# Scores and turns of two heads taken together in every second slot of a decoder layer's attention

## The chip, the cores and the metric

The kernel runs on one core of one Trainium2 chip. The metric is the device time of one execution in microseconds (us); of several runs the median is given. Five engines work side by side, each on its own list of instructions in order: PE (TensorE; PEld are its weight loads), DVE (VectorE), ACT (ScalarE), POOL (GpSimd) and SP (SyncE, which here only issues DMAs). They wait for each other by semaphores.

## The reference

One decoder layer on 8 sequences of 224 tokens with 512 features: self-attention with 16 heads of 32 features and a fixed bias on the scores, cross-attention to a context with a causal mask, and a mixture of 8 experts, two of them per token. After each part the input is added and a layer norm is taken. All in float32.

```python
Q, K, V = split(x @ Wq.T + bq), split(x @ Wk.T + bk), split(x @ Wv.T + bv)   # 16 heads of 32
scores = Q @ K.T / sqrt(32) + prior_lambda * gaussian_mask                    # 224 x 224 a head
x = layernorm(x + (softmax(scores) @ V) @ Wo.T + bo)
q, k, v = x @ Wq2.T, ctx @ Wk2.T, ctx @ Wv2.T
scores = where(causal, -inf, q @ k.T / sqrt(32))
x = layernorm(x + (softmax(scores) @ v) @ Wout.T + b_out)
x = layernorm(x + sum over the two best experts of gate * (x @ We.T + be))
```

## The kernel before

The attention is cut into 16 steps `i`: steps 0 to 7 are the self-attention of the 8 sequences, steps 8 to 15 the cross-attention. A step is cut into 16 slots `n`, one for each head; step 15 has 21 slots, to empty the pipeline. Each head passes through this chain, and each link is on another engine:

- PE, `pe_scores` (L508): two matmuls write the scores of head n into `score_bank[n % 2]`. It waits for `biased` of head n - 2, which frees that bank.
- DVE, `dve_bias_max` (L801): adds the bias, keeps the row maximum, writes `probs[n % 4]`, signals `biased`. It waits for the head's scores and for the turn of head n - 4.
- ACT, `act_exp` (L714): the exponential and its row sums.
- DVE, `dve_recip` (L818; in cross steps also `dve_keep_sum`, L810), then POOL, `pool_norm` (L906 self, L903 cross): the division; it signals `normed`.
- PE, `pe_turn_probs` (L520): transposes the head's probabilities into `turn_bank[n % 2]`, four matmuls in self steps and three in cross steps. It waits for `normed` of the head and for the copy of head n - 2, which frees the bank.
- DVE (L728) or, for every fourth head, ACT (L726), `copy_turned`: copies the turned block into `probs_t`.
- PE, `pe_values` (L542): for a group of four heads, probabilities times values, in every fourth slot.

The loop over n is written out on each engine, and the order inside a slot is the order of the code. PE's list is made in `pe_step` (L586). In slot n it takes the scores of head n + 1, the turn of head n - 3 (`LT`), in every fourth slot a value group, and then `pieces[n]`: matmuls of other work that fill the slot (L423, and L454 for source turns). These are, in order, the turns of the next step's inputs (`x` and in cross steps `c`, halves 0 and 1, in slots 0 to 2, table `TURN_SLOTS`), the output projection of the step before last (`o`, slots 2 to 4, 23 matmuls in slots 2 and 3), and the next step's query, key and value projections (`p`, `v`). A source half is split into two planes by ACT (L615) and then DVE (L621), which frees the bank, and the `o` pieces in banks 0 and 1 wait for halves 0 and 1 of `x` (`x_lo`).

On DVE, slot n holds, in this order: `dve_bias_max` of head n, the copy of head n - 4, the reciprocal of head n - 1, and then what is due of the splits, row sums and layer norm (`leaves_at(end, n - 1)`, so the split of the source half of slot 0 stands at the end of DVE's slot 1). On ACT, slot 10 holds the copy of the value projection's first half (`act_values`, L735) and then `act_norm_rows` (L753), ahead of the exponential of head 11 and the copy of head 7.

In step 7 the weights of the cross-attention, and in step 14 those of two experts, are split into planes by ACT, DVE and POOL beside the heads (`JOBS_AT`). After step 15 the rows are routed to experts, multiplied tile by tile, gathered and normalised (from 647 us on); the change does not touch that part.

Of the kernel before, what the change touches and what calls it, by code (L numbers as in the profile page):

```python
# [30 lines left out]
H, HD = 16, 32  # L31
# [21 lines left out]
LT, LC, LV = 3, 4, 5  # L53
# [109 lines left out]
def schedule(nxt, with_output):  # L163
    slots, end = fill_slots(nxt, with_output) if nxt else last_fill_slots()
    assert not nxt or end[("p", 3)] == H - 1
    return slots, end
# [17 lines left out]
def decoder_layer(nc, a, out):  # L184
    with ExitStack() as ctx:  # L185
        def sb(name, shape, dt=F32, stack=ctx):
            return stack.enter_context(nc.sbuf_tensor(name, shape, dt))
# [110 lines left out]
        before = sb("before", [P, P], BF16, moe)  # L298
# [63 lines left out]
        def head(i, n):  # L362

            return i * H + n + 1

        def copies(i, n):


            if n < 0:
                i, n = i - 1, n + H  # L370
            if n % 4 == 3:
                return copied_act, i * (H // 4) + n // 4 + 1
            return copied_dve, i * (H - H // 4) + n - n // 4 + 1
# [13 lines left out]
        def key_tiles(kind, qt):  # L387

            return qt + 1 if cross(kind) else NT

        def turned_at(kind, qt, kt):

            if cross(kind) and kt == 1:
                return S
            return kt * S + qt * T
# [102 lines left out]
        def pe_scores(pe, i, kind, n):  # L498
            unit, slot = divmod(n, 8)
            c, j = divmod(slot, HC)  # L500
            st, o = stacks[unit], c * S
            if slot == 0:
                pe.wait_ge(stacked[unit], i * 16 * STACK_DMAS + 16 * STACK_DMAS)
            if not (isinstance(i, int) and i == 0 and n < 2):
                pe.wait_ge(biased, head(i, n - 2))
            for qt in range(NT):
                w = key_tiles(kind, qt) * T
                last = nc.tensor.matmul(score_bank[n % 2][0:T, qt * S:qt * S + w],  # L508
                                        st[:, j, 0, o + qt * T:o + qt * T + T], st[:, j, 1, o:o + w],
                                        start=True, stop=True)  # L510
            last.then_inc(scored, 1)

        def pe_turn_probs(pe, i, kind, n):
            pe.wait_ge(normed, head(i, n))
            if not (isinstance(i, int) and i == 0 and n < 2):
                pe.wait_ge(*copies(i, n - 2))
            for qt in range(NT):
                for kt in range(key_tiles(kind, qt)):
                    o = turned_at(kind, qt, kt)
                    last = nc.tensor.transpose(turn_bank[n % 2][0:T, o:o + T],  # L520
                                               probs[:, n % P_RING, qt, kt * T:kt * T + T], ident[0:T, 0:T])
            last.then_inc(turned, 1)
# [5 lines left out]
        def pe_values(pe, i, kind, g):  # L528

            unit, c = divmod(g, 2)  # L530
            if c == 0 and not (isinstance(i, int) and i == 0):
                pe.wait_ge(att_lo, i * 2 + unit - 1)
            if c == 0:
                pe.wait_ge(v_placed[unit], i * 16 + 16)
            pe.wait_ge(*copies(i, 4 * g + 2))
            pe.wait_ge(*copies(i, 4 * g + 3))
            for kt in range(NT):
                q0 = T if cross(kind) and kt == 1 else 0
                o = turned_at(kind, q0 // T, kt)
                for j in range(HC):  # L540
                    n = HC * g + j
                    last = nc.tensor.matmul(value_bank[unit][HD * j:HD * j + HD, c * S + q0:c * S + S],  # L542
                                            values[:, kt, n * HD:n * HD + HD], probs_t[:, n % T_RING, o:o + S - q0],
                                            start=kt == 0, stop=kt == NT - 1)
            last.then_inc(pv_done, 1)
# [21 lines left out]
        def pe_piece(pe, i, kinds, piece):  # L567

            before2, before, _, nxt = kinds
            what, f, m = piece  # L570
            if what in ("c", "x"):
                pe_turn_source(pe, i + 1, nxt, what, f)
            elif what == "p":
                pe_projection_piece(pe, i + 1, nxt, f, m)
            elif what == "v":
                pe_value_piece(pe, i + 1, nxt, f, m)
            elif what == "o":
                pe_output_piece(pe, i - 2, before2, f, m, (x_lo, i * 2 + 3) if nxt else (qk_lo, i * 4 + 3))
            elif what == "O":
                pe_output_piece(pe, i - 1, before, f, m, (m_lo, EARLY - 1))  # L580
            elif what == "t":
                pe_turn_tile(pe, f)
            elif what == "l":
                pe_logits(pe, f)

        def pe_step(pe, i, kinds):  # L586
            before2, before, kind, nxt = kinds
            pieces, _ = schedule(nxt, before2)
            for n in range(H if nxt else DRAIN):

                if n < H - 1:
                    pe_scores(pe, i, kind, n + 1)
                elif nxt:
                    pe_scores(pe, i + 1, nxt, 0)
                if n - LT < 0:
                    if before:
                        pe_turn_probs(pe, i - 1, before, n - LT + H)
                elif n - LT < H:
                    pe_turn_probs(pe, i, kind, n - LT)
                if (n - LV) % VGROUP == VGROUP - 1:  # L600
                    if n - LV >= 0:
                        pe_values(pe, i, kind, (n - LV) // VGROUP)
                    elif before:
                        pe_values(pe, i - 1, before, (n - LV + H) // VGROUP)
                if n < H:
                    for piece in pieces[n]:
                        pe_piece(pe, i, kinds, piece)
                if n == H + 1:
                    pe_turn_logits(pe, 0)
# [551 lines left out]
        def pe_turn_logits(pe, group):  # L1161

            pe.wait_ge(logits_copied, 2 * group + 2)
            lo, hi = GROUPS[group]
            for t in range(lo, hi):
                last = nc.tensor.transpose(proj_bank[0][:, (t - lo) * NE:(t - lo) * NE + NE],
                                           logits_t[:, t * P:t * P + P], ident[0:NE, 0:NE])
            last.then_inc(logits_turned, 1)
# [514 lines left out]
```

## Time and profile before

| | before |
|---|---|
| median of 3 runs | 898.9 us (889.31 to 899.75) |
| the profiled execution, its own time | 893.98 us |
| its span, first to last instruction | 892.2 us |
| PE busy | 749.6 us (84%) |
| DVE busy | 555.2 us (62%) |
| ACT busy | 488.3 us (55%) |
| POOL busy | 389.4 us (44%) |
| mean granted clock of TensorE | 0.924 of 2.4 GHz |

The share of a whole span is a mean over stages with different limits: the attention's 16 steps take from 34 to 647 us, and what follows has other limits. A step is read best in the order of time, one engine at a time. In a row of the timeline the first number is the start in us from the span's start, the second the length of the merged row; "[0.48 <-DVE src_c L621]" says that the engine stood idle for 0.48 us just before and which instruction ended that. The end of a PE row is modelled, so PE's pace is read from start to start.

### The profile page before, as it was taken

The page shows a single profiled execution, that of the slowest core. Times are in us where ns is not written, and L with a number is a line of the kernel's source. Part 1 is how long each engine was busy: PE and PEld are TensorE (multiplying, and loading weights), DVE is VectorE, ACT ScalarE, POOL GpSimd, SP SyncE. Part 2 cuts the span into 40 slices and gives each one's busy share as a digit, 9 for nine tenths or more (in the row PEclk, how much of TensorE's full clock was granted, in tenths as well). Part 3 has the DMA queues.
Part 4 walks back from the last instruction along what each step waited for, and adds up shares of the span by engine and source line. Part 5 has one row for each costly group of instructions (what it writes and reads, how often), then busy time and mean ns, then how long its engine had stood idle before and what let it go on. Part 6 is the DMA issues. An engine that isn't in the chain of part 4 may idle for free. (4 is left out here: it accounts for less than half of the span.)

```text
span 892.2 us, 19659 instructions
## 1 busy us (share of the span) xinstructions
PE 749.6 (84%) x5662; PEld 619.9 (69%) x5663; DVE 555.2 (62%) x2198; ACT 488.3 (55%) x1518; POOL 389.4 (44%) x562
## 2 busy tenths in 40 slices
PE   4799999999999989999999999988973379999400
PEld 4588888888888878887888878767541158888300
DVE  4356786776867767777777778657758432212186
ACT  5466767667676766656666566566536023333113
POOL 0065645535455374645636456394615700000371
PEclk9889999999999999999999999989996579999755
DMA  7584565764658775475764756647248545556476
GB/s 216 140 223 121 144 190 125 194 169 122 185 128 227 197 200 147 99 168 134 174 146 108 165 136 158 189 104 197 66 137 329 200 125 162 165 163 168 126 220 213
DMA packets 76931, 146.71 MB, mean 164 GB/s; under 512 B 13667, under 2 KB 38723, under 8 KB 75619
## 3 DMA queue, kind: packets, MB, share of 16 engines
q1 hardware_dynamic: 67346, 122.08, 52.3%
q0 software_dynamic: 4480, 14.68, 5.0%
q10 hardware_dynamic: 5040, 9.18, 2.7%
q8 instruction: 30, 0.49, 0.3%
q14 instruction: 35, 0.28, 0.1%
HBM read 65.37 MB, written 36.24 MB: 114 GB/s over the span
## 5 line engine op out<-in xcount | busy, mean ns | idle before, releaser
L714 ACT ACTIVATE probs<-probs,neg_max 112x224 f32<-112x224 f32 (+1 forms) x512 | 229.2, 450 | 65.3 <-DVE neg_max L801 64.1
L906 POOL TENSOR_TENSOR probs<-probs,recip 112x448 f32<-112x448 f32 x128 | 118.8, 933 | 161.0 <-DVE recip L818 161.0
L801 DVE CUSTOM_DVE_ANT_0 probs<-score_bank,late_bias 112x224 f32<-112x224 f32 (+1 forms) x384 | 126.3, 366 | 85.3 <-PE turn_bank L520 83.3
L903 POOL TENSOR_TENSOR probs<-probs,recip 112x112 f32<-112x112 f32 (+1 forms) x256 | 113.2, 466 | 134.6 <-DVE recip L818 134.6
L423 PE MATMUL proj_bank<-src_x,weights 128*128 128x224 f32 x1152 | 153.7, 286 | 7.2 <-DVE weights L693 4.2
L423 PEld LDWEIGHTS proj_bank<-src_x,weights 128*128 128x128 f32 x1152 | 141.7, 199 | 9.4 <-issue 5.6
L520 PE MATMUL turn_bank<-ident,probs 112*112 112x112 f32 x896 | 130.6, 262 | 10.1 <-DVE probs_t L728 3.5
L728 DVE COPY probs_t<-turn_bank 112x448 f32<-112x448 f32 (+1 forms) x192 | 107.3, 559 | 1.4 <-PE turn_bank L520 1.3
L423 PE MATMUL proj_bank<-experts,xt 128*128 x420 | 106.6, 404 | 0.7 <-DVE xt L1472 0.7
L520 PEld LDWEIGHTS turn_bank<-ident,probs 112*112 112x112 f32 x896 | 93.4, 134 | 14.9 <-issue 6.0
L508 PE MATMUL score_bank<-stack 96*112 96x224 f32 (+1 forms) x512 | 98.8, 275 | 5.1 <-DVE neg_max L801 5.0
L423 PE MATMUL proj_bank<-weights,attended 128*112 128x512 f32 x384 | 102.1, 405 | 0.5
L714 ACT ACTIVATION_READ_ACCUMULATOR probs<-probs,neg_max 112x1 f32 x512 | 97.0, 190 | 0.0
L508 PEld LDWEIGHTS score_bank<-stack 96*112 96x112 f32 x512 | 82.9, 180 | 18.2 <-DVE neg_max L801 5.5
L423 PEld LDWEIGHTS proj_bank<-experts,xt 128*128 128x128 f32 x420 | 77.6, 191 | 16.4 <-issue 1.0
L1338 POOL DMA_INDIRECT gathered<-product_rows,place x28 | 28.6, 1020 | 132.0 <-DMA product_rows<-y_out 123.8
L423 PEld LDWEIGHTS proj_bank<-weights,attended 128*112 128x112 f32 x384 | 63.6, 175 | 25.6 <-issue 5.1
L1472 DVE TENSOR_TENSOR xt<-turn_bank,xt 128x512 fp32r<-128x512 f32 x35 | 24.2, 691 | 88.5 <-ACT xt L1294 88.5
L423 PE MATMUL proj_bank<-weights,src_x 128*112 128x512 f32 x192 | 55.8, 418 | 2.6 <-DVE qk L622 2.6
L542 PE MATMUL value_bank<-probs_t,values 112*32 112x224 f32 (+1 forms) x1024 | 56.3, 338 | 0.6 <-ACT probs_t L726 0.6
L423 PE MATMUL proj_bank<-weights,src_c 128*112 128x512 f32 x192 | 56.0, 413 | 0.8 <-DVE qk L621 0.8
L801 DVE CUSTOM_DVE_ANT_0 probs<-score_bank,mask_bias 112x112 f32<-112x112 f32 (+1 forms) x128 | 37.1, 325 | 26.7 <-PE turn_bank L520 26.6
(131 smaller groups left out, 1105.6 us busy)
## 6 DMA issues: line engine op xcount, KB each, us to landing
stack<-qk SPq DMA_DIRECT2D x384, 112.0 KB, 2.3
sorted_rows<-in_x SPq DMA_DIRECT2D x7, 1280.0 KB, 6.9
rows_x<-sorted_rows SPq DMA_DIRECT2D x35, 256.0 KB, 3.1
product_rows<-y_out ACTq DMA_DIRECT2D x35, 256.0 KB, 3.4
raw_expert<-in_experts SPq DMA_DIRECT2D x8, 1024.0 KB, 9.5
values<-values_next SPq DMA_DIRECT2D x32, 224.0 KB, 3.5
x_rows<-rows SPq DMA_DIRECT2D x15, 448.0 KB, 3.4
nat_x<-in_x SPq DMA_DIRECT2D x8, 448.0 KB, 4.1
```

The costliest lines, as they stand in the source:

```text
L423: last = nc.tensor.matmul(ps, lhs, rhs, start=first, stop=end)
L508: last = nc.tensor.matmul(score_bank[n % 2][0:T, qt * S:qt * S + w], st[:, j, 0, o + qt * T:o + qt * T + T], st[:, j, 1, o:o + w], start=T ...
L520: last = nc.tensor.transpose(turn_bank[n % 2][0:T, o:o + T], probs[:, n % P_RING, qt, kt * T:kt * T + T], ident[0:T, 0:T])
L542: last = nc.tensor.matmul(value_bank[unit][HD * j:HD * j + HD, c * S + q0:c * S + S], values[:, kt, n * HD:n * HD + HD], probs_t[:, n % T_ ...
L714: last = nc.scalar.activation(probs[:, r, qt, 0:w], probs[:, r, qt, 0:w], ACT.Exp, bias=neg_max[:, r, qt:qt + 1], scale=-1.0, accum_out=ro ...
L728: nc.vector.tensor_copy(probs_t[:, n % T_RING, 0:w], turn_bank[n % 2][0:T, 0:w]).then_inc(copied_dve, 1)
L801: last = nc.vector.tensor_tensor_reduce(probs[:, r, qt, 0:w], score_bank[n % 2][0:T, qt * S:qt * S + w], bias[:, qt, 0:w], -SCALE, -MASKED ...
L903: last = nc.gpsimd.tensor_tensor(probs[:, r, qt, 0:w], probs[:, r, qt, 0:w], recip[:, r, qt:qt + 1].broadcast_to((T, w)), ALU.mult)
L906: last = nc.gpsimd.tensor_tensor(probs[:, r], probs[:, r], recip[:, r, :].rearrange("p (a b) -> p a b", b=1).broadcast_to((T, NT, S)), ALU ...
L1338: nc.gpsimd.indirect_dma_start(gathered[:, t, k, :], None, products_dram[:, :], bass.IndirectOffsetOnAxis(ap=place[:, at:at + 1], axis=0)) ...
L1472: nc.vector.tensor_tensor(xt[:, s, 1, :, :], turn_bank[s][:, :].rearrange("p (c n) -> p c n", c=KC), xt[:, s, 0, :, :], ALU.subtract).then ...
```

## The change

In even slots PE now takes the scores of heads n + 1 and n + 2 and then the turns of heads n - 3 and n - 2, and in odd slots neither. Value groups and pieces keep their slots, and so stand behind the two heads' work. Scores and turns of the heads with even numbers are so issued a slot earlier than before, those with odd numbers in the same slot. The waits are those of before. Nothing changes on the other engines, and the number of instructions stays the same.

```diff
             for n in range(H if nxt else DRAIN):
 
-                if n < H - 1:
-                    pe_scores(pe, i, kind, n + 1)
-                elif nxt:
-                    pe_scores(pe, i + 1, nxt, 0)
-                if n - LT < 0:
-                    if before:
-                        pe_turn_probs(pe, i - 1, before, n - LT + H)
-                elif n - LT < H:
-                    pe_turn_probs(pe, i, kind, n - LT)
+                if n % 2 == 0:
+
+                    for m in (n + 1, n + 2):
+                        if m < H:
+                            pe_scores(pe, i, kind, m)
+                        elif nxt and m == H:
+                            pe_scores(pe, i + 1, nxt, 0)
+                    for m in (n - LT, n - LT + 1):
+                        if m < 0:
+                            if before:
+                                pe_turn_probs(pe, i - 1, before, m + H)
+                        elif m < H:
+                            pe_turn_probs(pe, i, kind, m)
                 if (n - LV) % VGROUP == VGROUP - 1:
```

PE in the loop over self steps, before, from the source turn of slot 0 to the start of slot 2's output pieces (score_bank0 holds the scores of even heads, score_bank1 of odd ones; proj_bank0 and proj_bank1 take the halves 0 and 1 of the next input):

```order
L454 MATMUL proj_bank0<-ident,nat_x 128x112 x4
L505 REGISTER_ALU
L508 MATMUL score_bank0<-stack0 112x224 x2
L514 REGISTER_ALU
L516 REGISTER_ALU
L520 MATMUL turn_bank0<-ident,probs 112x112 x4
L454 MATMUL proj_bank1<-ident,nat_x 128x112 x4
L505 REGISTER_ALU
L508 MATMUL score_bank1<-stack0 112x224 x2
L516 REGISTER_ALU
L520 MATMUL turn_bank1<-ident,probs 112x112 x4
L554 ISA
```

The same place in the changed kernel:

```order
L454 MATMUL proj_bank0<-ident,nat_x 128x112 x4
L454 MATMUL proj_bank1<-ident,nat_x 128x112 x4
L505 REGISTER_ALU
L508 MATMUL score_bank1<-stack0 112x224 x2
L505 REGISTER_ALU
L508 MATMUL score_bank0<-stack0 112x224 x2
L516 REGISTER_ALU
L520 MATMUL turn_bank1<-ident,probs 112x112 x4
L516 REGISTER_ALU
L520 MATMUL turn_bank0<-ident,probs 112x112 x4
L554 ISA
```

The scores of head 2 and the turn of head 14 of the step before went ahead of both source turns (they stand before the first row now), and the scores of head 4 and the turn of head 0, which stood in slot 3 behind twelve output pieces, now stand ahead of all 23.

DVE at the same place, before and after alike, from the bias of head 1 (slot 1) to the bias of head 2 (slot 2):

```order
L801 ISA probs,neg_max<-score_bank1,late_bias 112x224
L801 ISA neg_max 112x1
L801 ISA probs,neg_max<-score_bank1,late_bias 112x224
L801 ISA neg_max 112x1
L721 REGISTER_ALU
L728 COPY probs_t<-turn_bank1 112x448
L818 RECIPROCAL recip<-row_sum 112x2
L633 ISA
L621 TENSOR_TENSOR src_x<-proj_bank0,src_x 128x448
L795 REGISTER_ALU
L378 ISA
L801 ISA probs,neg_max<-score_bank0,late_bias 112x224
```

The bias of head 2 stands behind the split of source half 0 (L621); nothing moved here.

PE in the same loop at slots 11 and 12, before, from the pieces of slot 11 to the pieces of slot 12 (`proj_bank1<-weights2,src_x` is the value projection's second half, the turn in turn_bank1 is that of head 9):

```order
L423 MATMUL proj_bank1<-weights2,src_x 112x512 x7
L505 REGISTER_ALU
L508 MATMUL score_bank1<-stack1 112x224 x2
L516 REGISTER_ALU
L520 MATMUL turn_bank1<-ident,probs 112x112 x4
L542 MATMUL value_bank0<-probs_t,values 32x224 x8
L423 MATMUL proj_bank1<-weights2,src_x 112x512
```

The changed kernel from the pieces of slots 10 and 11 on:

```order
L423 MATMUL proj_bank1<-weights2,src_x 112x512 x11
L505 REGISTER_ALU
L508 MATMUL score_bank1<-stack1 112x224 x2
L505 REGISTER_ALU
L508 MATMUL score_bank0<-stack1 112x224 x2
L516 REGISTER_ALU
L520 MATMUL turn_bank1<-ident,probs 112x112 x4
L516 REGISTER_ALU
L520 MATMUL turn_bank0<-ident,probs 112x112 x4
L542 MATMUL value_bank0<-probs_t,values 32x224 x8
L423 MATMUL proj_bank1<-weights2,src_x 112x512
```

The pieces of slots 10 and 11 stand together behind the heads of slot 10, so the first value half, the three pieces just ahead of these, ends one head's work later than before, and head 10's turn stands ahead of the value group.

## Rows read from the trace of the kernel before

**Rows 1.** The page's first line.

```profile
span 892.2 us, 19659 instructions
```

**Rows 2.** Windows: start:end, length, busy us of each engine, PEclk; steps 2-6, then 9-13.

```profile
109.62:295.96 186.34, 185.27 (x1562) 156.00 (x1561) 133.27 (x561) 127.51 (x430) 92.78 (x106) 1.00 0.61 162
375.92:559.28 183.36, 178.71 (x1522) 152.19 (x1521) 138.71 (x620) 115.60 (x410) 98.48 (x196) 1.00 0.61 145
```

**Rows 3.** Timeline of PE, start of self step 6: start, length, line, operation, names, count.

```profile
258.68 0.37 PE L508 MATMUL score_bank<-stack 96*112 96x224 f32 x2
...
259.36 0.96 PE L542 MATMUL value_bank<-probs_t,values 112*32 112x224 f32 x16
260.26 0.60 PE L454 MATMUL proj_bank<-ident,nat_x 112*128 112x112 f32 x4
...
260.91 0.55 PE L520 MATMUL turn_bank<-ident,probs 112*112 112x112 f32 x4
261.30 0.55 PE L454 MATMUL proj_bank<-ident,nat_x 112*128 112x112 f32 x4
261.61 0.44 PE L508 MATMUL score_bank<-stack 96*112 96x224 f32 x2
...
265.52 0.37 PE L508 MATMUL score_bank<-stack 96*112 96x224 f32 x2
265.73 0.55 PE L520 MATMUL turn_bank<-ident,probs 112*112 112x112 f32 x4
266.05 2.78 PE L423 MATMUL proj_bank<-weights,attended 128*112 128x512 f32 x11
268.67 0.37 PE L508 MATMUL score_bank<-stack 96*112 96x224 f32 x2
```

**Rows 4.** Timeline of DVE, and one row of ACT, same stretch.

```profile
260.42 0.38 DVE L801 CUSTOM_DVE_ANT_0 probs<-score_bank,late_bias 112x224 f32<-112x224 f32 x1
261.04 0.62 DVE L728 COPY probs_t<-turn_bank 112x448 f32<-112x448 f32 x1
261.65 0.60 DVE L621 TENSOR_TENSOR src_x<-proj_bank,src_x 128x448 fp32r<-128x448 f32 x1
262.17 0.38 DVE L801 CUSTOM_DVE_ANT_0 probs<-score_bank,late_bias 112x224 f32<-112x224 f32 x1
...
260.90 0.54 ACT L615 ACTIVATE src_x<-proj_bank 128x448 fp32r<-128x448 f32 x1 [0.31 <-PE proj_bank L454]
```

**Rows 5.** Timeline of PE and ACT, slots 10 to 12 of the same step.

```profile
282.08 0.38 PE L508 MATMUL score_bank<-stack 96*112 96x224 f32 x2
...
286.52 0.36 PE L508 MATMUL score_bank<-stack 96*112 96x224 f32 x2
287.08 0.57 PE L520 MATMUL turn_bank<-ident,probs 112*112 112x112 f32 x4 [0.19 <-ACT probs_t L726]
...
283.57 0.60 ACT L735 ACTIVATE values_next<-proj_bank 112x512 f32<-112x512 f32 x1 [1.11 <-PE proj_bank L423]
...
286.41 0.52 ACT L726 ACTIVATE probs_t<-turn_bank 112x448 f32<-112x448 f32 x1
```

**Rows 6.** Timeline of PE and POOL, slots 14 and 15 of step 7.

```profile
333.93 0.59 PE L520 MATMUL turn_bank<-ident,probs 112*112 112x112 f32 x4 [1.78 <-POOL probs L906]
...
335.07 2.72 POOL L906 TENSOR_TENSOR probs<-probs,recip 112x448 f32<-112x448 f32 x3
```

**Rows 7.** Timeline of PE in step 1; windows behind this wait and that of Rows 6.

```profile
79.91 2.48 PE L423 MATMUL proj_bank<-src_x,weights 128*128 128x224 f32 x14 [1.61 <-DVE src_x L621]
...
80.90:84.20 3.30, 3.30 (x19) 3.30 (x18) 0.66 (x5) 1.07 (x5) 0.66 (x1) 0.50 0.83 183
...
333.90:336.10 2.20, 2.17 (x20) 2.17 (x21) 0.85 (x6) 0.64 (x2) 2.20 (x3) 1.00 0.00 0
```

**Rows 8.** Timeline of PE, second source turn of cross step 10.

```profile
415.88 0.60 PE L454 MATMUL proj_bank<-ident,nat_x 112*128 112x112 f32 x4 [0.41 <-DVE src_c L621]
```

**Rows 9.** Timeline of PE, slots 10 and 11 of step 15.

```profile
627.55 1.61 PE L423 MATMUL proj_bank<-weights,attended 128*112 128x512 f32 x6
...
630.84 0.47 PE L520 MATMUL turn_bank<-ident,probs 112*112 112x112 f32 x3 [1.48 <-DVE probs_t L728]
```

## The prediction

> **What bounds the kernel now.** I read the page first, for its span [rows 1], then the windows, one for a run of like steps, and then the timeline of one self step, engine by engine. The windows say who sets the pace. In steps 2 to 6 PE is busy for 185.27 of 186.34 us, at the full clock; in steps 9 to 13 for 178.71 of 183.36 us [rows 2]. DVE, next in line, is busy for 133 and 139 us. So PE bounds the attention, and the order of its list costs next to nothing as it stands: in five self steps 1.07 us could be won in all, in five cross steps 4.65. No wait that the change takes away can be worth more than that there. What the change can do is add waits, so the question is what stands behind each wait of PE in the new order.
>
> **What the change asks of the others.** Before, PE in slot n needed the bias of head n - 1 (for the scores of n + 1), and the norm of head n - 3. Now PE in an even slot also needs the bias of head n (for the scores of n + 2), the norm of head n - 2 and the copy of head n - 4, which DVE makes in its own slot n. DVE so has to be a whole slot further at the start of an even slot than it had to be, and what stands behind is the work of two slots. In most slots it is that far, as the scores it needs also come a slot earlier. I worked each of the eight pairs through with the lengths of the timeline, and three places don't fit.
>
> **Place 1, slot 2 of self steps 2 to 6.** Times run from the scores of head 1 (258.68 us) [rows 3]. Before, the source turn of half 0 starts at 1.58. One head's scores and turn take 0.53 (265.52 to 266.05), and now a second head's stand ahead of it, so it starts at 2.11. ACT takes it up 0.64 after its start (260.26 to 260.90) and needs 0.54 [rows 3, 4]: 3.29. DVE's split follows some 0.07 later and takes 0.52 (261.65 to 262.17): 3.88. Only behind that split stands the bias of head 2, 0.62 long as that of head 1 (260.42 to 261.04), with 0.08 for its last read: 4.58. So the scores of head 4 start at about 4.65, where PE is ready for them at 3.13, 0.2 after those of head 3 (261.61, that is 2.93): a wait of some 1.5 us, with the turns of heads 15 and 0 and all 23 output pieces behind it. Before, these scores stood in slot 3, at 6.84, behind twelve pieces that covered the whole chain. After the wait come 0.21 for the scores, 0.39 and 0.32 for two turns, and 23 pieces at 0.238 (11 of them from 266.05 to 268.67): slot 4 starts at 11.05, instead of 9.99 (268.67). That is less than the wait, since the first pieces used to wait for the splits too, and now find them done. Loss 1.06 a step, five steps: **5.3 us**. Steps 0 and 1 have no output pieces; there the pieces wait for both splits anyway, as they do now [rows 7], and I take nothing. In cross steps the context's halves are turned first, and PE already waits for their splits [rows 8]; worked in the same way, slot 4 starts within 0.1 of where it did. Nothing there.
>
> **Place 2, slot 12.** The turn of head 9 waits for ACT's copy of head 7, which stands behind the copy of the first value half and the rows' norm. From slot 10 (282.08), that value copy starts after 1.49, and the copy of head 7 ends after 4.85 (286.41 + 0.52); the turn starts at 5.00, where 4.65 would do (slot 12 at 4.44, plus 0.21) [rows 5]. Now the first value half ends a head's work, 0.53, later, as slot 10 begins with two heads: the copy ends at 5.38, the turn starts at 5.53. The turn's place is 4.44 plus the scores of two heads at 0.21, 4.86. The wait grows from 0.35 to 0.67: 0.32 a step, in steps 2 to 6 and 8 to 13, **3.5 us**.
>
> **Place 3, where POOL is late: steps 7 and 14.** POOL splits weights and clears a mask between the norms, and in slot 14 of step 7 PE waits 1.78 us for a norm [rows 6]. The next norm ends near 336.0 (a third of the row at 335.07). Before, a slot of pieces, about 1.9, lay between the turns that need them. Now the second turn stands directly behind the first, and two slots of pieces behind both; 0.3 of that slot's time PE would have waited anyway. I take 1.5, and the same in step 14: **3.0 us**, with bounds 0 and 3.8.
>
> **The last step.** In slot 11 of step 15 a turn waits 1.48 us for a copy; six output pieces of slot 10, 1.45 us from 627.55 to the next scores, run before it and will now stand behind it [rows 9]: **1.5 us**, from 0 to 3.
>
> **The pairing itself.** The same matmuls run. A turn group takes 0.32 us before pieces (265.73 to 266.05), but 0.39 before other transposes (260.91 to 261.30) [rows 3]; with two groups in a row one of each pair moves from the first kind to the second, 0.07. Against it, one step from scores to turns is saved, and I see no price for that in a row. 128 pairs: 0 to 9 us. I take half, **4.5 us**.
>
> **The clock.** After a wait of 1.61 us in step 1, PE ran at 1.2 GHz (0.50) for the 3.3 us that follow; after one of 1.78 us in step 7 it stayed at 2.4 GHz (1.00) [rows 7]. The new wait of place 1 is as long as these two, five times. One in two gives 2.5 falls, and each costs half of 3.4 us: **4.3 us**, with bounds 0 and 8.5. On this the Trainium skill, page "TensorE: Matmul & The Clock Gate", section "HAM oscillation — how this bites in real kernels", says that waits that recur between bursts of matmuls can throttle the array anew in every turn of a loop. By that all five would fall, 8.5 us; the first of the two waits agrees with it, the second does not.
>
> **The sum.** 5.3 + 3.5 + 3.0 + 1.5 + 4.5 + 4.3 = 22.1 us. The profiled execution took 893.98 us (a span of 892.2 [rows 1] and 1.8 around it), which lies between the lowest run, 889.31, and the median, 898.9. So 916 us.
>
> **The rivals.**
>
> *The waits are absorbed; about 900 us.* A late slot may be caught up by pieces that now find their inputs done, as in place 1, where a wait of 1.5 costs 1.06. If place 1 costs half, place 2 nothing and the pairing nothing, 2.7 + 3.0 remain, 900 us. Against it: PE is busy for over 97% of these steps [rows 2], so nothing is there to catch up with. A change that does nothing at all, 894 to 899, falls in here.
>
> *The clock falls each time; about 925 us.* All five waits of place 1 are followed by the slow clock, and pairing costs its full 0.07: 22.1 + 4.2 + 4.5 = 31 us. For it, step 1; against it, step 7 [rows 7].
>
> *Faster; about 878 us.* PE's long waits sit in steps 7, 14 and 15 (1.78, 1.48 [rows 6, 9]), and scores that come a slot earlier let DVE start a slot earlier on even heads, which could pull the norms ahead and end these waits. It decides if the late norms come from late scores. They come from POOL's own list: three norms follow one another without a gap in the row at 335.07 [rows 6]. To save 18 us it would need every wait of PE in steps 2 to 13 (1.07 + 4.65, and what step 7 has) and those of the last two steps, with no new one.
>
> **How the numbers follow.** What can be told from no change here is about 2%, 18 us. Chances: the sum as worked out 0.50; absorbed 0.26; the clock each time 0.19; faster 0.05. The first lies at 22 with bounds of its own from 12 (places 1 to 3 and nothing else) to 30, so about 0.36 of its 0.50 is over 18 us. Slower 0.55, same 0.40, faster 0.05. The range reaches from the absorbed case, 898, to all upper bounds together, 5.3 + 3.5 + 3.8 + 3 + 9 + 8.5 = 33 us, and a few runs' spread: 932.
>
> **What would show it.** In the profile after: a row of PE scores in slot 2 of self steps with an idle of about 1.5 us, ended by DVE's L801, and a self step of some 38.7 us instead of 37.3; turns in slot 12 with an idle that ACT's L726 ended, twice as long as before; slots 14 of step 7 with two turns in a row, both behind POOL; windows with a granted clock under 1.00 between 110 and 560 us. The prediction is wrong if the scores' wait in slot 2 is missing (then DVE's order hides more than I think), or if steps grow where I put nothing, above all in cross steps.

## The result, and the profile after

The changed kernel takes 914.76 us (median of 4 runs, 911.0 to 917.45), the kernel before on the same chip 895.66 us: a ratio of 1.0205, 95% interval 1.0174 to 1.0237. It is slower beyond the spread, by about 2%. The forecast was 916 us. The profiled execution after is the longest of the four, 917.45 us, 23.5 us over the profiled one of before.

The first line of the page after, and the windows of steps 2 to 6 and 9 to 13 (columns as in [rows 2]):

```profile
span 915.6 us, 19659 instructions
...
113.51:306.95 193.44, 184.27 (x1563) 156.21 (x1562) 132.86 (x561) 126.90 (x430) 92.67 (x105) 1.00 0.59 156
393.12:579.19 186.07, 180.08 (x1520) 152.04 (x1520) 139.09 (x620) 114.67 (x411) 98.73 (x196) 1.00 0.60 143
```

Against [rows 2], the five self steps take 193.44 instead of 186.34 us, with PE busy for 184.27 instead of 185.27: the steps are 7.1 us longer, and PE's idle time in them went from 1.07 to 9.17 us. The granted clock is 1.00 in both stretches, as before. What PE waited for in steps 2 to 6, before and then after, stands in the view of waits (us in total, times, longest):

```profile
PE turn_bank L520 <- ACT probs_t L726: 0.4, 2, 0.2
```

```profile
PE score_bank L508 <- DVE neg_max L805: 6.6, 5, 1.3
PE turn_bank L520 <- ACT probs_t L730: 1.4, 3, 0.5
PE turn_bank L520 <- POOL probs L910: 1.1, 2, 0.6
```

**Place 1.** The timeline of step 6 after, PE, then ACT and DVE, which answers to [rows 3, 4] (the step starts at 268.21 us; lines behind the edit are 4 higher, so L801 is now L805, and L621 is L625):

```profile
268.21 0.58 PE L508 MATMUL score_bank<-stack 96*112 96x224 f32 x4
...
272.90 0.46 PE L508 MATMUL score_bank<-stack 96*112 96x224 f32 x2 [1.32 <-DVE neg_max L805]
...
273.90 5.58 PE L423 MATMUL proj_bank<-weights,attended 128*112 128x512 f32 x23
...
279.32 0.58 PE L508 MATMUL score_bank<-stack 96*112 96x224 f32 x4
```

```profile
271.03 0.54 ACT L619 ACTIVATE src_x<-proj_bank 128x448 fp32r<-128x448 f32 x1 [0.91 <-PE proj_bank L454]
...
271.61 0.62 DVE L625 TENSOR_TENSOR src_x<-proj_bank,src_x 128x448 fp32r<-128x448 f32 x1 [0.34 <-ACT src_x L619]
...
272.15 0.38 DVE L805 CUSTOM_DVE_ANT_0 probs<-score_bank,late_bias 112x224 f32<-112x224 f32 x1
272.76 0.62 DVE L732 COPY probs_t<-turn_bank 112x448 f32<-112x448 f32 x1
```

The scores of head 4 wait 1.32 us for the bias of head 2, which stands behind the split (271.61) on DVE. Slot 4 starts at 279.32 - 268.21 = 11.11 us of the step, where it started at 9.99.

**Place 2.** PE, POOL and ACT in slot 12 of the same step, which answers to [rows 5]:

```profile
297.14 0.58 PE L508 MATMUL score_bank<-stack 96*112 96x224 f32 x4
...
298.30 0.95 PE L520 MATMUL turn_bank<-ident,probs 112*112 112x112 f32 x8 [0.57 <-POOL probs L910]
...
295.28 1.51 ACT L757 ACTIVATE rows<-rows,neg_mean_rstd,rstd 112x512 f32<-112x512 f32 x2
...
297.62 0.53 ACT L730 ACTIVATE probs_t<-turn_bank 112x448 f32<-112x448 f32 x1
```

The wait is 0.57 instead of 0.19 us. ACT's copy ends at 298.15, just ahead of the turns at 298.30; POOL, which the view names, ends a norm at nearly the same time.

**The other steps.** A step is counted from the start of its head 1's scores to that of the next step's. From the starts of these rows:

| step | 0 | 1 | 2 | 3 | 4 | 5 | 6 | 7 | 8 | 9 | 10 | 11 | 12 | 13 | 14 |
|---|---|---|---|---|---|---|---|---|---|---|---|---|---|---|---|
| before | 40.42 | 35.09 | 37.33 | 37.25 | 37.22 | 37.25 | 37.29 | 42.58 | 37.37 | 36.78 | 36.68 | 36.61 | 36.66 | 36.63 | 45.38 |
| after | 41.33 | 38.97 | 38.70 | 38.69 | 38.65 | 38.67 | 38.73 | 45.20 | 37.97 | 37.30 | 36.99 | 37.27 | 37.27 | 37.27 | 47.14 |

Step 0 starts 0.9 us earlier and so ends where it did. In step 15 the last output piece starts 51.56 us behind the start, before 49.10; what follows takes 2.3 us longer.

Three waits stand in slot 6 of steps 1, 7 and 14, where the prediction had none. PE in step 1, with the ACT row behind it (first fence), and then PE and ACT in steps 7 and 14:

```profile
87.08 0.78 ACT L620 ACTIVATE qk<-proj_bank,qkv_bias 128x224 fp32r<-128x224 f32 x2 [4.66 <-DMA stack<-qk]
...
90.09 0.72 PE L508 MATMUL score_bank<-stack 96*112 96x224 f32 x2 [2.52 <-DVE neg_max L805]
```

```profile
325.08 0.46 PE L508 MATMUL score_bank<-stack 96*112 96x224 f32 x2 [1.31 <-DMA stack<-qk]
...
592.86 0.63 ACT L692 ACTIVATE experts<-raw_expert 128x512 fp32r<-128x512 f32 x1 [6.29 <-DMA raw_expert<-in_experts]
...
595.09 0.71 PE L520 MATMUL turn_bank<-ident,probs 112*112 112x112 f32 x3 [2.76 <-DVE probs_t L732]
```

Behind all three stands the landing of a DMA: a stack's ahead of ACT's split in step 1 (the exponentials stand behind it, and DVE behind them), a stack's for the scores of head 8 in step 7 (asked for in slot 6 now, in slot 7 before), an expert's weights ahead of ACT's exponentials in step 14. PE used to have a slot of pieces more to do until then. In step 1 PE's clock is at half behind the wait:

```profile
90.10:96.80 6.70, 6.11 (x24) 5.25 (x25) 4.40 (x20) 4.51 (x17) 2.80 (x3) 0.50 0.43 166
```

### The profile page after: what moved, and what is told of

It is laid out like the page before. It is cut to its first block and busy times, and to the rows that moved or that the text cites. A ratio compares the mean times of both kernels' runs of the same rounds, so it can differ in the third digit from the quotient of the medians.

```text
span 915.6 us, 19659 instructions
## 1 busy us (share of the span) xinstructions
PE 755.7 (83%) x5662; PEld 624.3 (68%) x5663; DVE 554.4 (61%) x2198; ACT 486.7 (53%) x1518; POOL 390.2 (43%) x562
## 5 line engine op out<-in xcount | busy, mean ns | idle before, releaser
L805 DVE CUSTOM_DVE_ANT_0 probs<-score_bank,late_bias 112x224 f32<-112x224 f32 (+1 forms) x384 | 125.6, 364 | 55.7 <-PE turn_bank L520 54.5
L423 PE MATMUL proj_bank<-src_x,weights 128*128 128x224 f32 x1152 | 145.1, 284 | 5.5 <-DVE weights L697 5.5
L520 PE MATMUL turn_bank<-ident,probs 112*112 112x112 f32 x896 | 112.6, 264 | 14.1 <-DVE probs_t L732 4.1
L520 PEld LDWEIGHTS turn_bank<-ident,probs 112*112 112x112 f32 x896 | 90.6, 135 | 19.8 <-issue 7.3
L508 PE MATMUL score_bank<-stack 96*112 96x224 f32 (+1 forms) x512 | 81.3, 276 | 23.5 <-DVE neg_max L805 22.1
L423 PE MATMUL proj_bank<-weights,attended 128*112 128x512 f32 x384 | 99.1, 408 | 0.1
L508 PEld LDWEIGHTS score_bank<-stack 96*112 96x112 f32 x512 | 69.1, 179 | 33.2 <-DVE neg_max L805 21.7
L423 PEld LDWEIGHTS proj_bank<-weights,attended 128*112 128x112 f32 x384 | 66.8, 178 | 25.4 <-issue 4.9
L814 DVE TENSOR_SCALAR row_sum<-row_sum 112x2 f32<-112x2 f32 x128 | 43.1, 337 | 18.2 <-ACT probs L718 18.1
L423 PE MATMUL proj_bank<-weights,src_x 128*112 128x512 f32 x192 | 51.6, 409 | 1.4 <-DVE qk L626 1.4
L423 PE MATMUL proj_bank<-src_c,weights 128*128 128x224 f32 x384 | 52.6, 289 | 0.0
```

What stands on the lines that cost most here:

```text
L423: last = nc.tensor.matmul(ps, lhs, rhs, start=first, stop=end)
L520: last = nc.tensor.transpose(turn_bank[n % 2][0:T, o:o + T], probs[:, n % P_RING, qt, kt * T:kt * T + T], ident[0:T, 0:T])
L805: last = nc.vector.tensor_tensor_reduce(probs[:, r, qt, 0:w], score_bank[n % 2][0:T, qt * S:qt * S + w], bias[:, qt, 0:w], -SCALE, -MASKED ...
L814: nc.vector.tensor_scalar(row_sum[:, r, :], row_sum[:, r, :], 0.5, None, ALU.max).then_inc(sum_kept, 1)
```

## The experiments

All but e2 and e9 to e11 alter which slots take pairs, by this edit of the changed kernel, with another condition in each:

```diff
-                if n % 2 == 0:
-                    for m in (n + 1, n + 2):
...
-                    for m in (n - LT, n - LT + 1):
...
+                heads = (0,) if CONDITION else (0, 1) if n % 2 == 0 else ()
+                for m in [n + 1 + d for d in heads]:
...
+                for m in [n - LT + d for d in heads]:
```

Where the condition holds, a slot takes one head as before the change. The whole times of one kernel differ by 3 us and more, as much as one place is worth, so a place is read from the length of its steps, which repeat within 0.1 us in steps 2 to 6 and 9 to 13. A ratio is always to the kernel before on the same chip, and stands against the 1.0205 of the change.

**e1: place 1 undone.**

```diff
+ CONDITION: before2 and not cross(nxt or kind) and n < 4
```

> In self steps 2 to 6, slots 0 to 3 take one head each again; all else stays as in the changed kernel. Theory (the loss of a self step sits in one wait, that of head 4's scores for DVE's bias of head 2, behind the split of source half 0): the wait of 1.3 us in slot 2 goes, slot 4 starts 1.1 us earlier, each of these five steps takes 37.6 instead of 38.7 us, and the time falls by 5.6 us from 914.8 to about 909. Rival (two heads in a row cost something in every pair): two pairs of eight are gone, a quarter of the 1.4 us a step, so 38.35 us a step and a time of about 913.

Measured: 912.04 us, ratio 1.019 (1.0121 to 1.026). Steps 2 to 6 take 37.63, 37.54, 37.57, 37.58 and 37.63 us, and slot 4 of step 6 starts at 9.99, as before. That is the theory's 37.6 a step. The ratio fell by 0.0015, 1.3 us, with an interval far wider than that; in the profiled run step 14 took 48.16 us, 1.0 more than after.

**e2: ACT's norm behind the copy of head 7.**

```diff
-                if before2 and n == end[("o", 3)] + 6:
+                if before2 and n == end[("o", 3)] + 7:
                     act_norm_rows(act, i - 2)
```

> The changed kernel with ACT's norm of the finished rows one slot later, behind the copy of head 7 instead of ahead of it. Theory (slot 12 loses what the turn of head 9 waits for that copy): the growth of slot 12, 0.37 us in self steps and about 0.65 in cross steps, goes, and with it what the kernel before lost there too (0.2 to 0.35), so 0.4 to 0.9 us in each of eleven steps: 5 to 10 us, a time of 905 to 910. Rival (the next wait stands right behind: POOL's norm of head 10, which PE now also wants in slot 12): in self steps POOL ends that wait at nearly the same moment, and no more than 0.1 us a step comes back there; about 911 or more.

Measured: 913.67 us, ratio 1.0189 (1.0149 to 1.0229). Slots 12 and 13 of step 6 take 4.69 us (after 5.03, before 4.65), those of step 12 4.42 (after 4.79, before 4.12). The eleven steps are 3.2 us shorter together. In self steps 0.20 to 0.34 of the 0.37 us came back, in cross steps 0.36 to 0.49 of 0.60 to 0.68, but nothing in step 10: the norm is the larger part of the cause, not all of it, and the 5 us expected at least did not come back. The turns of step 6 in this kernel show what is next:

```profile
297.77 0.55 PE L520 MATMUL turn_bank<-ident,probs 112*112 112x112 f32 x4
...
298.52 0.59 PE L520 MATMUL turn_bank<-ident,probs 112*112 112x112 f32 x4 [0.20 <-POOL probs L910]
```

Head 9's turn no longer waits, head 10's does, for POOL: the rival named the engine that is next, but 0.34 us came back in this step where it allowed 0.1. In the ratio the gain is 1.4 us; step 7 took 47.42 us in the profiled run, 2.2 more than after.

**e3 and e12: steps 0 and 1 single, twice; e11: the kernel before, once more.**

```diff
+ CONDITION: not before2
```

> Steps 0 and 1, which have no output pieces, take one head in each slot again; all other steps stay in pairs. Theory (in step 1 the scores of heads 7 and 8 are asked of DVE a slot earlier, while DVE stands behind ACT, and ACT behind the landing of the stack DMA): the waits of 2.5 and 0.6 us in slot 6 of step 1 go, step 1 takes 35.1 instead of 39.0 us, and the time falls by 3 to 4 us, to about 911. Rival (step 1 only pays for what step 0 had won by 0.9 us, or for a clock that falls in any case): the wait moves into the pieces of the same slot, step 1 stays over 37.5, and the time falls by under 1.5 us.

Measured: 914.35 us, ratio 1.02 (1.0158 to 1.0241). Step 1 takes 38.34 us: one head a slot, and the long step is still there, as the rival had it. The theory seemed to fall. Two rows of PE in this run, and a window behind each (PEclk is the third number from the end):

```profile
79.72 1.82 PE L423 MATMUL proj_bank<-src_x,weights 128*128 128x224 f32 x14 [1.60 <-DVE src_x L624]
...
89.83 0.71 PE L508 MATMUL score_bank<-stack 96*112 96x224 f32 x2 [2.28 <-DVE neg_max L804]
```

```profile
79.75:83.10 3.35, 3.35 (x30) 3.35 (x31) 1.53 (x10) 1.47 (x5) 1.34 (x2) 1.00 0.82 178
89.90:96.10 6.20, 6.20 (x24) 5.40 (x25) 4.92 (x22) 4.90 (x18) 2.80 (x3) 0.50 0.58 192
```

After the same wait of 1.6 us as in [rows 7] the clock stayed at 1.00, where the kernel before had 0.50. PE came early to the results behind the stack's DMA, waited 2.28 us, and then ran at half clock. To tell the clock from the pairs of later steps, this kernel and the kernel before ran again.

> Steps 0 and 1 single and the others in pairs, profiled once more. Theory of the clock: step 1 takes 35.1 or 38.3 us; 35.1 if half the clock is granted for the 3.4 us after the wait of 1.6 us, 38.3 if it is not and PE so comes to the wait for the stack's DMA 2.3 us early. Rival (the pairs of the later steps): 38.3 us again with any clock.

> The kernel before, profiled once more. Theory (step 1 with one head in each slot takes 35.1 or 38.3 us, according to whether TensorE's clock falls after the wait for the first source splits): step 1 takes one of these two lengths, and the others are as before within 0.1 us but for 7, 14 and 15, in which the clock falls in other places. Rival (the run with steps 0 and 1 single was longer in step 1 for another reason, the pairs of the later steps): step 1 takes 35.1 us, here and in every kernel whose steps 2 to 15 are single.

Measured: 913.57 and 897.33 us (one run each). Step 1 takes 34.94 us in e12 and 35.41 in e11: the pairs of later steps are not the cause. In e12 the clock was at 0.50 after the first wait and no long wait followed; in e11 it fell after neither wait, a third course that the theory did not have. PE in e11, and then ACT's split at the DMA, in e11 and in e12:

```profile
90.35 0.46 PE L508 MATMUL score_bank<-stack 96*112 96x224 f32 x2 [1.78 <-DVE neg_max L801]
```

```profile
87.33 0.79 ACT L616 ACTIVATE qk<-proj_bank,qkv_bias 128x224 fp32r<-128x224 f32 x2 [4.54 <-DMA stack<-qk]
```

```profile
87.00 0.79 ACT L619 ACTIVATE qk<-proj_bank,qkv_bias 128x224 fp32r<-128x224 f32 x2 [4.09 <-DMA stack<-qk]
```

These rows settle it. Step 1 starts at 75.35 us in e11 and at 75.47 in e12; from ACT's split to the end of the step it is 23.43 and 23.41 us. It is 23.43 in before, e8 and e10 as well, however long PE waited (1.78 us in e11, 0.88 in e10, 0.2 at most in the others). So with one head a slot the landing of the DMA, 11.5 to 12.7 us into the step, decides its length, and PE has time to spare. Where PE's clock was at half for 6.8 us behind the landing, the rest took 25.87 us (e3, single) and 25.92 to 26.91 (seven profiles with pairs of scores: after, e1, e2, e4 to e6, e9); in e7, with pairs of turns and no half clock there, 24.27. Of the 3.9 us by which step 1 grew, 0.9 is a later landing (12.54 against 11.66), and 3.0 stand behind it, where the clock is at half. In e3 the fall alone cost 2.44 (25.87 against 23.43); the other 0.6 were not taken apart. That fall came in seven of seven profiles with pairs of scores and in one of six with single slots, so most of it is the change's.

e11 also measures step 7 anew: 44.23 us, with the clock at 0.50 after the wait for POOL that [rows 7] shows at 1.00:

```profile
335.14 0.59 PE L520 MATMUL turn_bank<-ident,probs 112*112 112x112 f32 x4 [1.78 <-POOL probs L906]
```

```profile
336.10:339.40 3.30, 3.30 (x18) 3.30 (x18) 1.08 (x6) 1.90 (x6) 2.90 (x4) 0.50 0.00 0
```

So a fall behind the last wait for POOL costs 1.6 us, and of the five profiles with single slots in step 7 three have it (e5, e10, e11). It isn't where the change lost its 1.6 us in slots 12 to 15, though. With the clock at 1.00 these take 12.14 us in before and 12.18 in e8, both single, but 13.71 in e3, in pairs. The profile after has a fall too, but it lies ahead of the last wait for POOL, which takes up what it costs: 13.72 us. In e12, in pairs, it lies behind, and they take 15.21. The stretch at half clock and the wait in after, and then the two turns of slot 14 in e3:

```profile
342.70:346.00 3.30, 3.30 (x23) 2.50 (x14) 0.97 (x4) 1.78 (x6) 2.99 (x5) 0.50 0.00 0
348.13 0.59 PE L520 MATMUL turn_bank<-ident,probs 112*112 112x112 f32 x4 [0.43 <-POOL probs L910]
```

```profile
344.81 0.60 PE L520 MATMUL turn_bank<-ident,probs 112*112 112x112 f32 x4 [0.28 <-POOL probs L909]
346.92 0.60 PE L520 MATMUL turn_bank<-ident,probs 112*112 112x112 f32 x4 [1.52 <-POOL probs L909]
```

From the last of these turns the step still takes 4.02 us in both; in before, the same norm of POOL ends near 336.0, 2.5 us ahead of the end of the step. The pieces of two slots stand behind it now, where it was one. This is place 3, with the 1.5 us that it was given. The other 1.0 us of step 7 comes of slots 6 and 7 (6.46 against 5.06 us), less 0.4 won in slots 8 and 9.

**e4: step 15 single.**

```diff
+ CONDITION: not nxt
```

> Step 15, the last, takes one head in each slot again; all other steps stay in pairs. Theory (its pieces, which used to cover the wait for a copy, now stand behind the wait, and after that wait they run at the half clock): the waits of 1.5, 1.9 and 0.9 us in step 15 shrink to one of about 1.5, the twelve output pieces take 2.9 us instead of 5.1, and the time falls by 4.5 us, to about 910. Rival (the half clock there comes of the long lack of work in the last step, in pairs or not): the twelve pieces still take over 4.5 us, and the time falls by about 2 us.

Measured: 913.05 us, ratio 1.0181 (1.0141 to 1.022). From the start of step 15 to its last output piece 47.76 us instead of 51.56, with one turn wait of 1.21 us. The output pieces around it, after and then in e4:

```profile
646.15 0.52 PE L508 MATMUL score_bank<-stack 96*112 96x112 f32 x2 [1.87 <-DVE neg_max L805]
648.12 0.78 PE L520 MATMUL turn_bank<-ident,probs 112*112 112x112 f32 x3 [0.89 <-DVE probs_t L732]
648.58 5.13 PE L423 MATMUL proj_bank<-weights,attended 128*112 128x512 f32 x12
```

```profile
649.94 0.47 PE L520 MATMUL turn_bank<-ident,probs 112*112 112x112 f32 x3 [1.21 <-DVE probs_t L731]
650.18 1.60 PE L423 MATMUL proj_bank<-weights,attended 128*112 128x512 f32 x6
```

Twelve pieces at half clock took 5.13 us, six at full clock 1.60. The ratio is 0.0024 lower, 2.2 us, where 4.5 was expected. The waits and the slow pieces are there in the pairs; what they cost is not settled to a us, as this stretch took 47.8 to 50.4 us in five profiles with single slots and 49.4 to 51.6 in seven with pairs. What lies behind the last piece shows nothing: 238.4 to 241.2 us with single slots, 238.4 to 241.6 with pairs.

**e5: steps 7 and 14 single.**

```diff
+ CONDITION: (nxt and cross(nxt) and not cross(kind)) or (isinstance(i, int) and i == 14)
```

> Steps 7 and 14, in which POOL also splits weights, take one head in each slot again; all other steps stay in pairs. Theory (late norms of POOL now hold two heads' work and two slots of pieces instead of one): step 7 goes from 45.2 to 42.6 us and step 14 from 47.1 to 45.4, and the time falls by 4.4 us, to about 910. Rival (these steps end when POOL's list ends, in whatever order PE asks): both steps stay within 0.7 us of 45.2 and 47.1.

Measured: 910.41 us, ratio 1.0161 (1.0126 to 1.0196): 3.9 us less, near the theory's 4.4, but otherwise divided. Step 7 takes 44.17 us, as in e11: slots 6 and 7 take 5.02 us instead of 6.46, but slots 12 to 15, where POOL is late, 13.74 as after, since here the clock fell behind the last wait for POOL and cost as much as the pairs do. Step 14 takes 43.94 us, and not for the theory's reason: its slots 12 to 15 take 13.82 us instead of 14.64, slots 6 and 7 6.12 instead of 9.27. Its loss sits at the DMA wait shown above. Behind that wait the clock was at half in all eight profiles with pairs of turns in step 14, and in none of the six without.

**e6 and e7: scores alone in pairs, turns alone in pairs.** In e6 the loop over turns runs with `turns = (0,)` in every slot, in e7 that over scores.

```diff
+                turns = (0,)
-                for m in [n - LT + d for d in heads]:
+                for m in [n - LT + d for d in turns]:
```

> Only the scores are taken in pairs; the turns stand one in each slot, as before the change. Theory (place 1 and step 1 come of the scores, which are asked for a slot early; slot 12, steps 7, 14 and 15 come mostly of the turns): self steps 2 to 6 keep the 1.1 us of slot 2 and lose the growth of slot 12 (about 38.4 us each), step 1 stays near 39, the cross steps fall back to their 36.9 to 37.0 us of before, steps 7 and 14 come back by more than half; about 905 to 908. Rival (it takes the pair as such, in whichever kind): half of every loss stays, about 905 as well, but with 38.0 us for each self step and 37 for step 1.

> Only the turns are taken in pairs; the scores stand one in each slot, as before the change. Theory: the wait of the scores in slot 2 is gone, so self steps 2 to 6 take about 37.7 us and step 1 about 35 to 36; the growth of slot 12 in the cross steps, and most of that of steps 7, 14 and 15, stays; about 906 to 909. With the run of the paired scores the two losses should add up to that of the change, about 20 us, if each wait belongs to one of the two kinds. Rival: the pair as such costs, half in each kind: self steps at 38.0 us.

Measured: e6 903.26 us, ratio 1.0076 (1.0049 to 1.0102); e7 915.53 us, ratio 1.0216 (1.0185 to 1.0248). The self steps take 38.0 us in e6, the rival's figure (38.4 expected), and 38.6 in e7, where 37.7 was expected: there the theory failed. Step 1 went by the theory, 38.93 and 35.88 us. What PE waited for in steps 2 to 6, e6 and then e7:

```profile
PE score_bank L508 <- DVE neg_max L805: 4.7, 5, 0.9
```

```profile
PE turn_bank L520 <- DVE probs_t L732: 6.4, 5, 1.3
```

In e7 the turn of head 0 waits for the copy of head 14, which is the next thing on DVE behind the bias of head 2 (272.76 in the rows of place 1). The scores alone move slot 4 by 0.71 us, the turns alone by 1.07, both by 1.12: two requests wait at the same time for one late engine, and what each alone costs does not add up to what both cost. The steps 9 to 13 fall back to before in e6 (183.32 us), so slot 12 is lost by the turns, as expected. The turns alone cost the whole of what the change costs, and the two losses do not add up to it as expected: 0.0076 and 0.0216 against 0.0205.

**e8: pairs in quiet slots only.**

```diff
+ CONDITION: (not before2) or (not nxt) or (nxt and cross(nxt) and not cross(kind)) or (isinstance(i, int) and i == 14) or n < 4 or 10 <= n < 14
```

> Pairs only where the traces show no growth: slots 4 to 9, 14 and 15 of steps 2 to 6 and 8 to 13. Steps 0, 1, 7, 14 and 15, and slots 0 to 3 and 10 to 13 of the others, take one head each. Theory (the pair as such costs nothing): every step is within 0.1 us of before, and the time within 2 us of the kernel before, a ratio of 0.998 to 1.002. Rival (each pair costs 0.07 us in its transposes, as the prediction had it): 44 pairs, 3 us, a ratio of 1.003 to 1.004.

Measured: 899.78 us, ratio 1.0024 (0.9995 to 1.0053). Steps 2 to 6 take 186.27 us (before 186.34) with four pairs each: in self steps a pair that waits for nothing costs nothing. Steps 9 to 13 take 184.52 (before 183.37), which the theory did not have; in steps 10 to 13 0.2 to 0.3 us a step stand in slot 14, inside the two turns, and were not followed further. In the changed kernel slot 14 of these steps is as long as before within 0.02 us.

**e9: the split moved behind the copy.**

```diff
-                for what, f in leaves_at(end, n - 1):
+                due = leaves_at(end, n - 1)
+                if before2 and nxt and not cross(nxt):
+                    if n == 1:
+                        due = [leaf for leaf in due if leaf != ("x", 0)]
+                    if n == 2:
+                        due = [("x", 0)] + due
+                for what, f in due:
```

> The changed kernel, with DVE's split of source half 0 moved in self steps 2 to 6 from the end of DVE's slot 1 to behind the copy of head 14 in slot 2. Theory (in slot 2 the scores of head 4 and the turn of head 0 wait for a bias and a copy that stand behind that split): the bias of head 2 starts at once, the wait of the scores falls from 1.3 us to about 0.3, the pieces then wait for the split itself, and slot 4 starts 0.5 to 0.7 us earlier; 38.0 to 38.2 us a step instead of 38.7. Rival (DVE is late by the whole of its work, in whatever order it does it): the wait moves whole to the pieces, and the step stays within 0.2 us of 38.7.

Measured: 916.98 us, ratio 1.0217 (1.0173 to 1.0261). The self steps take 38.10 to 38.15 us, 0.55 less than after. PE in step 6 (start at 266.43):

```profile
270.14 0.46 PE L508 MATMUL score_bank<-stack 96*112 96x224 f32 x2 [0.35 <-DVE neg_max L805]
...
271.57 5.54 PE L423 MATMUL proj_bank<-weights,attended 128*112 128x512 f32 x23 [0.20 <-DVE src_x L625]
```

The wait fell from 1.32 to 0.35, and the pieces now wait 0.20 for the split: the order on DVE was the cause. The 2.9 us won in five steps do not show in the whole time, whose interval is 8 us wide.

**e10: the kernel before, with ACT's norm late.** The edit of e2, on the kernel before.

> The kernel before, with only ACT's norm of the finished rows one slot later, behind the copy of head 7. Theory (that copy holds the turn of head 9 in the kernel before too, for 0.2 to 0.35 us): each of eleven steps is 0.2 to 0.35 us shorter, 37.0 instead of 37.3 in self steps, together 2 to 4 us, a ratio of 0.996 to 0.998. Rival (nothing is won: another wait stands right behind, or the wait of 0.2 us was covered by the pieces): steps within 0.05 us of before, ratio 0.999 to 1.001.

Measured: 895.04 us against 897.27, ratio 0.9973 (0.9945 to 1.0). Steps 2 to 6 take 185.42 us (before 186.34), steps 8 to 13 219.75 (before 220.74): 1.9 us by the steps, just under the theory's 2 to 4. It is the fastest version here, by an interval that just reaches no change.

## Why the prediction came out as it did

The total was close, 916 against 914.76 us, but by terms that erred both ways, and so in part by luck: 8.8 us of the 22.1 did not come, and 6.2 came where nothing was put. Against the profiled pair, which is 23.5 us apart where the medians are 19.1, in us:

| term | predicted | measured |
|---|---|---|
| place 1, steps 2 to 6 | 5.3 | 5.6 (5 x 1.12) |
| place 2, slot 12 | 3.5 | 5.2 (self 5 x 0.37, steps 8 to 13 3.3) |
| steps 7 and 14 | 3.0 | 4.4 (step 7 2.6, of it 1.6 at POOL's norms; step 14 1.8) |
| step 15 | 1.5 | 2.5; by the medians of all profiles about 1.4 |
| pairing itself | 4.5 | none (-0.4 left over in steps 2 to 6) |
| clock in steps 2 to 6 | 4.3 | none |
| steps 0 and 1 | 0 | 3.9 (0.9 the landing, 3.0 at half clock) |
| behind step 15 | 0 | 2.3, which other runs have without the change |

- **Place 1** holds in place, order and size: slot 4 was forecast at 11.05 and came at 11.11; e1 and e9 show the cause. In cross steps slot 4 stayed where it was, as forecast (11.23 us of step 12, before 11.24). The working followed the scores only. e7 shows that the copy behind the same split would have cost nearly as much alone.
- **Place 2** holds in self steps (0.32 forecast, 0.37 measured) and was mis-sized in cross steps, 0.67 in step 12. The working took these over from a self step; there DVE is late as well, and the turn of head 10 waits for its copy of head 8 (PE, POOL and DVE in slots 10 to 14 of step 12, after):

```profile
531.09 0.50 PE L520 MATMUL turn_bank<-ident,probs 112*112 112x112 f32 x3 [0.16 <-DVE probs_t L732]
...
526.50 2.41 POOL L918 TENSOR_TENSOR residual<-residual,out_bias 112x1024 f32<-112x1024 f32 x1
...
526.97 1.96 DVE L814 TENSOR_SCALAR row_sum<-row_sum 112x2 f32<-112x2 f32 x1
...
535.99 0.16 DVE L814 TENSOR_SCALAR row_sum<-row_sum 112x2 f32<-112x2 f32 x1
```

The same operation takes 0.16 or 1.96 us; the long one ends at 528.93, POOL's addition beside it at 528.91, and the bias of head 12 stands behind it on DVE. The Trainium skill, page "SBUF — State Buffer", section "SBUF: two separate sides", says that GpSimd and some operations of VectorE share one port pair as a lock, which the one that starts first holds for its whole instruction while the other waits; these two ends agree with it. The kernel before has the long operation too (2.08 us in step 12). In e2, without the norm, DVE has no idle time from this operation to the copy of head 8, and slot 12 stays 0.30 us over before. No run here took the addition away, so that it is the cause of the rest is not shown.
- **Place 3** holds in step 7, in place, mechanism and size: 1.5 forecast, 1.6 measured at a clock of 1.00 (e3 against before and e8). It failed in step 14, whose slots 12 to 15 take 14.64 us against 14.20. What step 14 lost sits in slot 6 (9.27 against 7.20), at results behind a DMA (a wait of 2.76 us), and step 7 lost 1.4 more in the same slot (a wait of 1.31); there the prediction had no term.
- **Steps 0 and 1** were missed. "I take nothing" was right for slot 2, which the working looked at: slot 4 of step 1 starts at 8.93 us of the step after, at 9.09 in e11. It didn't look at slot 6, behind ACT's wait for the stack, which the profile of before had too (4.22 us there). A step that grew where nothing was put is what the prediction itself named as a sign of being wrong.
- **The pairing itself** was mis-sized, 4.5 for nothing: the 0.07 us between two kinds of neighbours of a turn group is no price of its own, as e8 shows in self steps.
- **The clock** was mis-sized where it was put: after five waits of 1.32 us in steps 2 to 6 the clock stayed at 1.00, in every kernel that has them. The rule of the Trainium skill on recurring waits (page "TensorE: Matmul & The Clock Gate", section "HAM oscillation — how this bites in real kernels"), applied as the prediction did, gave five falls there; these rows show none, and the page tells it of longer waits than these. The reasoning from one fall in two rested on two waits that repeat differently: that of step 1 was followed by 0.50 in before and e12 and by 1.00 in e3 and e11, that of step 7 by 1.00 in before and e8 and by 0.50 in e5, e10 and e11. It did fall behind the longer waits of steps 1, 14 and 15 (2.52, 2.76 and 1.87 us), for which no term stood. Between 110 and 560 us the profile after has one stretch at half clock, that of step 7.
- **The rivals.** "Absorbed" falls with the result and with the steps of e1. "The clock each time" falls with the windows above. "Faster" falls: with everything in pairs none of steps 1 to 14 became shorter.

## What to carry to other kernels

When an in-order engine is to ask for two results at once, list every result of the second request (bank, norm, copy), and look for what stands ahead of each on its engine in every slot, not only in the slot whose neighbours move. Pieces behind a wait cover nothing: a result that lands at a fixed time, such as a DMA's, costs most where the cover was moved behind it. A fall of the clock seen once after a wait is no rate; profile the kernel before twice ahead of putting a price on it. And compare a stretch only between profiles whose clock fell at the same place in it, or not at all: after and e11 have equal slots 12 to 15 in step 7 for two different reasons.

## What the runs showed of the hardware

The granted clock after one and the same wait differed between runs: after the 1.6 us in step 1 it was 0.50 in before, e8, e10 and e12, and 1.00 in e3 and e11. And where the end of a stretch is set by a DMA, half the clock ahead of the landing cost nothing here, and behind it cost time: in before, 3.4 us at 0.50 ahead of it left 23.43 us behind the landing, as in e11, where the clock did not fall; 6.8 us at 0.50 behind it added 2.4 us in e3, with one head a slot. In step 7 of after the same holds for POOL in place of the DMA: a fall ahead of the last wait for it left slots 12 to 15 at 13.72 us, and e3, without one, took 13.71.
